# Two relational layers and two convolutions on a sparse graph: own rows transposed ahead, spare tiles gathered for two strips, weights loaded once

## The chip, the core and the metric

The kernel runs on one core of a Trainium2 chip. The metric is the device time of one execution in microseconds (us). Three runs of the kernel before gave 3594.67 us as the median, from 3593.5 to 3595.85 us. Engines are named as the profile names them: PE (TensorE matmul), PEld (its weight loads), DVE (VectorE), ACT (ScalarE), POOL (GpSimd) and SP (SyncE, which only issues transfers here).

## What is computed

The inputs are 50,000 node rows of 128 floats, 25,000 directed edges with one of nine types, and weights and biases. Cut to what matters:

```python
# two relational layers; s runs over 9 types x 2 directions, count = edges into a node
for l in range(2):
    agg = segment_sum(output[srcs], seg)                # sums of gathered rows
    hidden = output @ W[l][-1] + b[l][-1]               # the node's own row
    for s in order:
        hidden = 2 * (hidden + agg[s] @ W[l][s] + count[s] * b[l][s]) / max(count[s], 1)
    output = relu(hidden) if l == 0 else hidden
x1 = layernorm(x + output)
# two graph convolutions with self loops and 1/sqrt(degree) on both ends
h  = relu(conv(x1, W1, b1))
y  = layernorm(x1 + relu(conv(h, W2, b2)))
```

Since the loop over s is linear in hidden, an edge's row enters the result times one coefficient, and a node's own row times another (`cself`). The kernel works these out first and then only gathers, multiplies and scatters.

## The kernel before, in words

The program runs six stages in turn, each a block that starts only when the one ahead has ended on every engine: `build_slots` sorts the edges into slots, `build_scales` works out coefficients, `relational` runs as r1 and r2, `convolution` as k1 and k2. The nodes are cut into 131 strips of 384 (`NSLOT`; three blocks of 128, `BL` = 3). Each strip has five tiles of edge slots (`TILES`): 0, 1, 3 and 4 with 128 slots, cut in four groups of 32 that share a type, and the spare tile 2 with 64 slots of its own. What does not fit goes to a preliminary tile that is worked off once, ahead of strip 0, and comes back through the DRAM table `yspare`.

Each engine has one program in order, and semaphores tie the five together. Buffers are two or four strips deep (`QUAD` = 4); the strips run in a hardware loop, four to a turn (`each_strip_of`, L2332).

**A strip of `relational`** (L2344). POOL gathers the source rows tile by tile with indirect transfers, five to a strip (`strip`, L2522; the gather is L2519), up to four strips ahead. PE turns the tiles (`turn_a` for tiles 0 to 2, L2831; `turn_b` for 3 and 4), ACT copies them from PSUM (`copy_a`, `copy_b`), PE multiplies each group of 32 by its type's weights (`product_a`, `product_b`, L2849). The 128 results of a tile must then be weighted by their coefficients and cut into three bf16 pieces whose sum is the float (`pieces`, L2611, two DVE subtractions for tiles 0 to 2 and two for 3 and 4). PE adds them up by node: one matmul for each of five tiles and three pieces against a 0/1 matrix (`selections`, L2607, one DVE comparison for each tile; `scatter`, L2869) into one accumulator, which also takes the biases (`b9` against `c9`, L2918) and the node's own row times `wself` (L2926). ACT copies the accumulator (`hidden`), PE turns it back into rows (`unturn`, L2882), and it goes out by way of `outb`.

The two layers differ before the change. In r1 (`late` true) DVE adds the bias as it empties PSUM (`with_bias`, L2585) and ACT multiplies by the coefficient (`weighted`, L2744). In r2 (`late` false) PE puts the biases into PSUM with two matmuls ahead of product_a and one ahead of product_b (`bias_a`, `bias_b`, L2842 to L2847), and DVE multiplies by the coefficient as it empties PSUM (`products`, L2576). In r1 DVE copies the finished rows (`out`, L2640); in r2 it adds the residual there and takes mean and variance, ACT takes the root (`deviation`, L2763), DVE the reciprocal times 1/sqrt(degree) (`norm`, L2659), and ACT scales the rows (`normalize`).

**The own rows.** SP loads 384 rows (`xin`), ACT scales them by `cself` (`scaled`, L2736, three operations), PE turns them (`own_turn`, L2879, three transposes), ACT copies the result from PSUM (`own_turned`, L2742), and `wself` multiplies that. This is done in both layers, in every strip.

**A strip of `convolution`** (L2948). POOL gathers for two strips at once, two tiles each and one spare tile that both share (L3062, five gathers for two strips). DVE builds the 0/1 matrices and the pieces directly from the gathered rows (L3111, L3123, L3125), PE scatters them, adds the own rows by a transpose, and multiplies by the weights afterwards. In k2 DVE then adds the residual and takes mean and variance (L3133 to L3141), adds eps times the degree (L3144), ACT takes the root (L3209).

**The heads.** Each of the four stages begins by loading its weights and biases on SP, cutting the biases into bf16 pieces on DVE, and moving those pieces to other partitions with further transfers (`moved`; L2475, in the convolutions L3031). PE waits for all of them. The tail of `build_scales` cuts two tables of row factors into bf16 pieces (`rows16`), writes them with 18 transfers (L2045), after that writes the spare coefficients (`cspare`, L2048), which POOL then gathers (`precoef`, L2065).

Of the kernel before, what the change touches and what calls it, by code (L numbers as in the profile page):

```python
# [20 lines left out]
FP32 = mybir.dt.float32  # L21
# [11 lines left out]
R = 9  # L33
# [1914 lines left out]
def build_scales(nc, sh, dram, res):  # L1948
# [18 lines left out]
    with ExitStack() as ctx:  # L1967
# [43 lines left out]
        zero = t("zero", [P, sh.OUT])  # L2011
        cspare = t("cspare", [P, NSP])

# [11 lines left out]
        rows_ps, rows_sb, rows_out = sem("rows_ps"), sem("rows_sb"), sem("rows_out")  # L2025
        halves_ready, joint_in = sem("halves_ready"), sem("joint_in")
        coef_ready, coef_out, gate, zeroed = sem("coef_ready"), sem("coef_out"), sem("gate"), sem("zeroed")
        pre_in = res["landed"]["c"][0]

        with nc.Block() as block:  # L2030
            @block.sync
            def _(sp):
                sp.wait_ge(consts, 2)
                sp.dma_start(dram["yspare"][0:sh.OUT, :].rearrange("(p c) d -> p (c d)", p=P), zero[:, :]).then_inc(zeroed, 16)
# [6 lines left out]
                sp.wait_ge(rows_sb, 1)  # L2041
                for k in range(2):
                    for i in range(3):
# [25 lines left out]
            def _(v):  # L2069
# [11 lines left out]
                V.tensor_copy(iotab[:, :], iota[:, 0:W])  # L2081
                V.tensor_copy(f(identb), f(ident))
# [130 lines left out]
                v.sem_inc(rows_sb, 1)  # L2213

            @block.scalar
            def _(act):
# [8 lines left out]
                C.activation(sdeg[:, :], deg[:, :], ACT.Sqrt).then_inc(sd_ready, 1)  # L2225

            @block.tensor
            def _(pe):
# [52 lines left out]
                for k, s in enumerate((cself, sdeg)):  # L2281
                    for q in range(4):
                        ins = M.transpose(ps_q[0:RW, k, q * P:(q + 1) * P], s[:, q * RW:(q + 1) * RW], ident[:, :])
# [60 lines left out]
def relational(nc, sh, name, last, gathered, own, residual, to, weights, bias, dram, res):  # L2344

    NS = sh.NS
    iota, ident, pre, precoef = res["iota"], res["ident"], res["pre"], res["precoef"]
    idx, rw = res["idx"], res["rw"]
# [1022 lines left out]
```

## Time and profile before

| | |
|---|---|
| median of three runs | 3594.67 us |
| profiled execution, its own time | 3592.48 us |
| its span, first to last instruction | 3590.8 us |
| PE busy | 3096.4 us (86%) |
| DVE busy | 2630.6 us (73%) |
| POOL busy | 2172.7 us (61%) |
| ACT busy | 1774.9 us (49%) |

The profiled execution's time lies 1.7 us over its span and 2.2 us under the median of the runs. Busy time counts an instruction from its start to its end; instructions of one engine can overlap by a little, a PE matmul by half its length, so the distance from one start to the next tells more than the length. The time that POOL takes between two gathers is shown as idle time that ended by "issue": it waited for no one.

### The profile page before, as it was taken

How to read it: one execution, taken by the hardware profiler on the slowest of the kernel's cores; microseconds unless marked ns; L12 is line 12 of the kernel's file. 1: busy time of each engine (PE TensorE's matmuls, PEld its weight loads, DVE VectorE, ACT ScalarE, POOL GpSimd, SP SyncE). 2: the span in 40 equal slices, each digit the busy share in tenths (PEclk: the TensorE clock that was granted, in tenths of full speed). 3: DMA queues.
4: the chain of work that ended last, by engine and by line, in shares of the span. 5: the costliest groups of instructions: out<-in, count | busy, mean ns of one | idle time of the engine just before them, and what ended most of it. 6: DMA issues, size and time to landing. Idle time of an engine off the chain costs nothing. (4 is left out here: it accounts for less than half of the span.)

```text
span 3590.8 us, 93190 instructions
## 1 busy us (share of the span) xinstructions
PE 3096.4 (86%) x28479; PEld 1972.1 (55%) x28507; DVE 2630.6 (73%) x8290; ACT 1774.9 (49%) x4849; POOL 2172.7 (61%) x2208
## 2 busy tenths in 40 slices
PE   5685859569999999996999999999799997877777
PEld 4574648536666666663555555555455554444444
DVE  4648989747777777765888888888745554888888
ACT  3340024236666666662555555555433333666666
POOL 0177700067777777766776666666377775555554
PEclk9999955579999999997999999999899998999999
DMA  0000010034444444433444444444356665666665
GB/s 16 1 3 2 4 60 3 22 92 113 113 111 110 113 113 111 111 99 101 138 134 131 130 131 133 133 130 130 96 159 177 176 177 148 175 187 186 187 186 164
DMA packets 307155, 404.54 MB, mean 113 GB/s; under 512 B 81669, under 2 KB 274987, under 8 KB 306891
## 3 DMA queue, kind: packets, MB, share of 16 engines
q1 hardware_dynamic: 237035, 280.96, 24.1%
q0 software_dynamic: 69984, 121.88, 16.4%
q8 instruction: 72, 1.18, 0.1%
q14 instruction: 64, 0.52, 0.1%
HBM read 291.52 MB, written 110.96 MB: 112 GB/s over the span
## 5 line engine op out<-in xcount | busy, mean ns | idle before, releaser
L2519 POOL DMA_INDIRECT r_xg<-dram_h,n_idx x655 | 634.3, 968 | 269.0 <-issue 237.9
L2519 POOL DMA_INDIRECT r_xg<-in_x,n_idx x655 | 653.6, 998 | 199.6 <-issue 199.0
L2873 PE MATMUL r_ps_h<-r_sel,r_y 128*128 128x384 bf16 x2620 | 725.3, 326 | 0.3 <-DVE r_y L2617 0.2
L3062 POOL DMA_INDIRECT k_xg<-dram_hs,n_gi x328 | 314.8, 960 | 237.0 <-PE k_ps_h L3273 111.8
L2873 PE MATMUL r_ps_h<-r_sel,r_yr 128*128 128x384 bf16 x1310 | 427.4, 326 | 0.0
L2615 DVE TENSOR_TENSOR r_yr<-r_y 128x384 f32<-128x384 f32 (+1 forms) x524 | 257.8, 492 | 214.1 <-ACT r_y L2750 169.7
L3268 PE MATMUL k_ps_h<-k_sel,k_xg 128*128 128x384 bf16 (+1 forms) x786 | 260.0, 331 | 178.0 <-DVE k_x L3125 106.8
L3062 POOL DMA_INDIRECT k_xg<-dram_x,n_gi x328 | 318.4, 971 | 149.4 <-issue 93.3
L2609 DVE TENSOR_SCALAR r_sel<-r_iota,n_rw 128x384 bf16<-128x384 f16 x1310 | 354.4, 319 | 31.4 <-DVE r_outb L2640 30.2
L2873 PEld LDWEIGHTS r_ps_h<-r_sel,r_y 128*128 128x128 bf16 x2620 | 256.2, 98 | 211.9 <-DVE r_y L2617 69.3
L1555 POOL DMA_INDIRECT dram_slots<-b_recs,b_rowi x196 | 215.9, 1102 | 225.4 <-DVEq L1679 163.3
L2750 ACT ACTIVATE r_y<-r_yt,n_rw 128x128 f32<-128x128 f32 (+1 forms) x655 | 220.0, 392 | 148.2 <-DVE r_yt L2590 130.8
L3123 DVE TENSOR_TENSOR k_xh<-k_xg 128x384 f32<-128x384 f32 (+1 forms) x262 | 127.7, 488 | 205.6 <-DMA k_xg<-dram_x,n_gi 200.1
L2617 DVE TENSOR_TENSOR r_y<-r_yr 128x384 bf16<-128x384 f32 (+1 forms) x524 | 259.4, 495 | 18.1
L3185 ACT ACTIVATE k_ht<-k_ps_h 128x384 f32<-128x384 f32 x262 | 126.0, 481 | 293.7 <-PE k_ps_o L3256 255.6
L2729 ACT ACTIVATE r_tb<-r_ps_t 128x256 f32<-128x256 f32 x264 | 101.7, 385 | 333.2 <-PE r_ps_t L2839 333.0
L3268 PE MATMUL k_ps_h<-k_sel,k_xh 128*128 128x384 bf16 (+1 forms) x786 | 257.5, 328 | 0.0
L3268 PE MATMUL k_ps_h<-k_sel,k_x 128*128 128x384 bf16 (+1 forms) x786 | 257.3, 327 | 0.0
L2736 ACT ACTIVATE r_xc<-r_xin,n_rw 128x128 f32<-128x128 f32 x780 | 253.5, 392 | 0.0
L3268 PEld LDWEIGHTS k_ps_h<-k_sel,k_xg 128*128 128x128 bf16 (+1 forms) x786 | 75.9, 97 | 310.7 <-issue 212.9
L2223 ACT ACTIVATE d_hot_t<-d_ps_t 128x1024 bf16<-128x1024 bf16 x88 | 80.6, 968 | 327.6 <-PE d_ps_t L2250 327.6
L2926 PE MATMUL r_ps_h<-r_xt,r_wself 128*128 128x384 f32 x524 | 240.6, 541 | 0.0
(407 smaller groups left out, 6936.0 us busy)
## 6 DMA issues: line engine op xcount, KB each, us to landing
dram_h<-r_outb SPq DMA_DIRECT2D x131, 192.0 KB, 1.9
r_xin<-dram_h SPq DMA_DIRECT2D x131, 192.0 KB
dram_x<-r_outb SPq DMA_DIRECT2D x131, 192.0 KB, 1.9
k_xin<-dram_x SPq DMA_DIRECT2D x131, 192.0 KB, 2.9
dram_hs<-k_outb SPq DMA_DIRECT2D x131, 192.0 KB
k_xin<-dram_hs SPq DMA_DIRECT2D x131, 192.0 KB
k_xres<-dram_x SPq DMA_DIRECT2D x131, 192.0 KB, 2.5
r_xin<-in_x SPq DMA_DIRECT2D x130, 192.0 KB
```

Source lines behind the costliest of these rows:

```text
L1555: G.indirect_dma_start(dram["slots"], bass.IndirectOffsetOnAxis(ap=rowi[:, c:c + 1], axis=0), recs[:, c, :], None).then_inc(scattered, 16)
L2519: G.indirect_dma_start(to_, None, gathered[0:sh.N, :], bass.IndirectOffsetOnAxis(ap=at, axis=0)) \
L2609: V.tensor_scalar(sel[:, q % 2, c, :], iota16[:, :], at_of(rw, j)[:, c:c + 1], None, ALU.is_equal)
L2615: V.tensor_tensor(yr[:, h, tiles, :], y[:, q, tiles, :], upper(y[:, q, tiles, :]), ALU.subtract).then_inc(rest_of, 1)
L2617: V.tensor_tensor(y2[:, h, tiles, :], yr[:, h, tiles, :], upper(yr[:, h, tiles, :]), ALU.subtract).then_inc(done, 1)
L2736: ins = C.activation(xc[:, b * D:(b + 1) * D], xin[:, q, b * D:(b + 1) * D], ACT.Copy, scale=at_of(rw, j)[:, at:at + 1])
L2750: ins = C.activation(y[0:n, q, c, :], yt[0:n, q % 2, c, :], ACT.Copy, scale=at_of(rw, j)[0:n, TILES + c:TILES + c + 1])
L2873: ins = M.matmul(acc, piece, sel[:, h, c, :], start=False, stop=c == last_tile and k == 2)
L2926: M.matmul(acc, wself[:, :], xt[:, :], start=False, stop=False)
L3062: G.indirect_dma_start(xg[:, i % 2, c, :], None, gathered[0:sh.N, :], bass.IndirectOffsetOnAxis(ap=gi[:, i, c:c + 1], axis=0)).then_inc(do ...
L3123: V.tensor_tensor(xh[:, s, tiles, :], xg[:, s, tiles, :], upper(xg[:, s, tiles, :]), ALU.subtract).then_inc(rest_sb, 1)
L3268: M.matmul(acc, piece, sel[part, s, c, :], start=c == 3 * h and k == 0, stop=False)
```

## The change

It keeps what is computed and its precision scheme, and makes these edits:

- The own rows of r1 come in transposed, from an input `in_xt` that is laid out so before the launch. SP loads them (`load_own`), and also the factors of the strip, one row of `crow` copied to 128 partitions (`load_cb`). DVE multiplies the two (`own_scaled`). r1 also writes its result transposed and already scaled (`hidden_scaled` on DVE, `store_hc` on SP) to `h1t`, and r2 loads that straight as the operand of `wself`. `scaled`, `own_turn`, `own_turned` and their PSUM bank are gone in both layers.
- The spare tile is gathered in even strips only, 128 slots for two strips.
- r2 adds its bias late and weights on ACT as r1 does; `bias_a`, `bias_b` and `products` are gone. The bias of tiles 0 to 2 is one DVE operation where it was two.
- DVE's order in a strip is new: the bias of the next strip's tiles 0 to 2 comes ahead of the second `selections`. The finished rows of r1 are copied by ACT (`rows_out`).
- The variance: eps and the degree go in by ACT's bias and scale, in three small root operations for one, and the DVE operations ahead of and behind them (`rs2`, `var`) are gone.
- k2 takes the spare tile in float32, with a float32 selection matrix (`selp`) and one matmul, not in three bf16 pieces (`SPLIT`).
- All weights and biases of the four stages are loaded, cut and moved in `build_scales`: transfers on SP, the small operations on POOL. The memory of zeros is a quarter as large and written four times. `crow` is written from there; the spare coefficients go out ahead of the row factors, and these go in two halves.

The core of the diff:

```diff
 def build_scales
             def _(sp):
+                sp.wait_ge(cleared, 1)
+                for l in range(2):
...
+                sp.wait_ge(split, 1)
+                for k in range(3):
+                    for l in range(2):
+                        sp.dma_start(b9[3 * k:3 * k + 3, l, :], bsp[0:1, :, l, :]).then_inc(moved, 16)
...
                 sp.wait_ge(consts, 2)
...
+                sp.wait_ge(coef_ready, 1)
+                sp.dma_start(dram["cspare"][0:sh.OUT, :].rearrange("(q s) o -> q (s o)", q=SPARE),
+                             cspare[SPARE:P, :]).then_inc(coef_out, 16)
+                sp.wait_ge(crow_sb, 1)
+                sp.dma_start(dram["crow"][0, :].rearrange("(a r p) -> r a p", a=4, p=P),
+                             crow[:, :].rearrange("r (a p) -> r a p", a=4)).then_inc(crow_out, 16)
                 for k in range(2):
+                    sp.wait_ge(rows_sb, k + 1)
...
             def _(pool):
+                G.memset(bt[:, :, :, :], 0.0).then_inc(cleared, 1)
+                G.memset(b27[:, :, :, :], 0.0).then_inc(part, 1)
+                pool.wait_ge(w_in, 16 * 4)
+                G.tensor_copy(bsp[:, 0, :, :], bs[:, :, :]).then_inc(part, 1)
...
                 G.memset(zero[:, :], 0.0).then_inc(consts, 1)
 def relational
+                def load_cb(j, q):
+                    sp.dma_start(cb[:, q, :], dram["crow"][0:1, bass.ds(j * NSLOT, NSLOT)].to_broadcast([D, NSLOT])) \
+                        .then_inc(cb_in[q], 16)
+                def store_hc(j, q):
+                    sp.dma_start(dram["h1t"][:, bass.ds(j * NSLOT, NSLOT)], hc[:, q, :]).then_inc(hc_out[q], 16)
                     if more:
-                        sp.wait_ge(xc_sb, j + 1)
-                        move_rows(sp, sh, own, xin[:, q, :], j + QUAD, False, own_in[q])
                         sp.wait_ge(closed, j + 1)
+                        load_ysp(j + QUAD, q)
                         load_c9(j + QUAD, q)
-                        load_ysp(j + QUAD, q)
+                        load_own(j + QUAD, q)
+                        if not last:
+                            sp.wait_ge(hc_sb, j - 1)
+                            store_hc(k, qk)
+                            if whole or k + QUAD < NS:
+                                load_cb(k + QUAD, qk)
...
+                        elif q % 2 == 0:
+                            gather(xg[:, q, 2, :], joint[:, j // 2, 0:1], land_a[q])
+                def own_scaled(j, q, quad):
+                    v.wait_ge(own_in[q], quad * 16 + 16)
+                    v.wait_ge(cb_in[q], quad * 16 + 16)
+                    V.tensor_tensor(xt[:, q % 2, :], xin[:, q, :], cb[:, q, :], ALU.mult).then_inc(xt_sb, 1)
+                def hidden_scaled(j, q, quad):
+                    v.wait_ge(ht_sb, j + 3)
+                    V.scalar_tensor_tensor(hc[:, q, :], ps_h[:, q % 2, 0:NSLOT], 0.0, cb[:, q, :], ALU.max, ALU.mult).then_inc(hc_sb, 1)
...
                 def step(j, q, quad):
...
                     pieces(j, q, slice(0, 3), ya_up, ya_rest, ya_sb)
                     v.wait_ge(yb_ps, j + 2)
                     with_bias(1, yt[:, q % 2, :, :]).then_inc(yb_raw, 1)
...
                         norm(j - 2, (q - 2) % QUAD)
...
+                    if more:
+                        selections(j + 1, nxt, FIRST)
+                    if not last and (whole or j >= 1):
+                        hidden_scaled(j - 1, prv, quad0)
+                    pieces(j, q, slice(3, 5), yb_up, yb_rest, yb_sb)
+                    if last and (whole or j >= 1):
+                        out(j - 1, prv, quad0)
+                    if more:
+                        v.wait_ge(ya_ps, j + 3)
+                        with_bias(0, yt[:, nxt % 2, :, :]).then_inc(ya_raw, 1)
+                    if last and (whole or j >= 1):
+                        variance(j - 1, prv)
+                    if more:
+                        selections(j + 1, nxt, SECOND)
+                        if not last:
+                            own_scaled(j + 1, nxt, quad1)
...
-                    if not late:
-                        bias_b()
...
+                    if last:
+                        pe.wait_ge(own_in[q], quad * 16 + 16)
+                        M.matmul(acc, wself, xin[:, q, :], start=False, stop=False)
+                    else:
+                        pe.wait_ge(xt_sb, j + 1)
+                        M.matmul(acc, wself, xt[:, q % 2, :], start=False, stop=False)
                     pe.wait_ge(ya_sb, j + 1)
                     scatter(acc, q, FIRST, -1)
-                    if more and not late:
-                        bias_a()
...
-                        own_turn(j + 1)
+                        product_a(j + 1, nxt)
                     pe.wait_ge(yb_sb, j + 1)
                     scatter(acc, q, SECOND, TILES - 1).then_inc(closed, 1)
 def convolution
+    SPLIT = (0, 1) if last else (0, 1, 2)
-                        sp.dma_start(b27[9 * b + 3 * k:9 * b + 3 * k + 3, b, :], bsp[0:1, :, :]).then_inc(moved, 16)
+                        V.tensor_scalar(selp[:, s, :], iota[:, 0:NSLOT], at(2), None, ALU.is_equal)
-                    V.tensor_tensor(var[:, h, :], mv[:, h, :, 1], at_of(gs, j)[:, 2 * BL:3 * BL], ALU.add).then_inc(add_sb, 1)
+                    if 2 not in SPLIT:
+                        pe.wait_ge(land[1][s], quad * 16 + 16)
+                        M.matmul(acc, xg[half, s, 2, :], selp[half, s, :], start=False, stop=False)
-                pe.wait_ge(w_in, 32)
-                pe.wait_ge(moved, 16 * 3 * BL)
```

## Rows read from the trace of the kernel before

**Rows 1.** Busy time by stretch: r1, r2, k2 (start:end, length, engines, clock, DMA).

```profile
732.00:1622.00 890.00, 860.55 (x8556) 528.98 (x8556) 612.41 (x1715) 543.61 (x1574) 658.43 (x660) 0.98 0.41 108
1622.00:2590.00 968.00, 930.29 (x8952) 538.13 (x8952) 802.25 (x2898) 514.45 (x1443) 644.65 (x668) 0.97 0.45 127
3030.00:3590.80 560.80, 416.04 (x2489) 243.25 (x2489) 466.04 (x1908) 369.51 (x1048) 314.79 (x328) 0.97 0.62 178
```

**Rows 2.** ACT's copy of the accumulator, line by stage (duration, first and last start).

```profile
L2758 ACT ACTIVATE r_ht<-r_ps_h x131: 465/468/491, 767.5 to 1613.6; 128x384 f32<-128x384 f32 x131
L2758 ACT ACTIVATE r_ht<-r_ps_h x131: 468/485/491, 1669.4 to 2582.4; 128x384 f32<-128x384 f32 x131
L3185 ACT ACTIVATE k_ht<-k_ps_h x131: 491/491/493, 2611.9 to 3026.5; 128x384 f32<-128x384 f32 x131
L3185 ACT ACTIVATE k_ht<-k_ps_h x131: 464/468/492, 3052.9 to 3579.9; 128x384 f32<-128x384 f32 x131
```

**Rows 3.** Groups by line, 780 to 1600 us (r1): busy, mean ns, idle before.

```profile
L2519 POOL DMA_INDIRECT r_xg<-in_x,n_idx x630 | 629.4, 999 | 192.0 <-issue 192.0
...
L2750 ACT ACTIVATE r_y<-r_yt,n_rw 128x128 f32<-128x128 f32 x630 | 211.6, 392 | 143.5 <-DVE r_yt L2590 126.1 <-DVE r_yt L2589 9.9 <-PE r_ps_h L2873 0.6
...
L2615 DVE TENSOR_TENSOR r_yr<-r_y 128x384 f32<-128x384 f32 x252 | 123.9, 492 | 175.4 <-ACT r_y L2750 164.2
```

**Rows 4.** PE in one strip of r1, in order of time (start, length).

```profile
1202.92 0.55 PE L2879 MATMUL r_ps_x<-n_ident,r_xc 128*128 128x128 f32 x3
1203.31 0.33 PE L2873 MATMUL r_ps_h<-r_sel,r_y 128*128 128x384 bf16 x1
...
1205.79 0.91 PE L2926 MATMUL r_ps_h<-r_xt,r_wself 128*128 128x384 f32 x2
```

**Rows 5.** One strip of r2 in order of time: bias matmuls, turning back, residual.

```profile
2103.70 0.28 PE L2847 MATMUL r_ps_y<-r_b,r_q 12*128 12x256 bf16 x1
2103.82 0.32 PE L2918 MATMUL r_ps_h<-r_c,r_b 9*128 9x384 bf16 x1
...
2107.52 0.34 PE L2843 MATMUL r_ps_y<-r_b,r_q 12*64 12x384 bf16 x1
...
2107.79 0.55 PE L2886 MATMUL r_ps_o<-n_ident,r_ht 128*128 128x128 f32 x3
...
2108.38 0.56 DVE L2648 TENSOR_TENSOR r_z<-r_ps_o,r_xres 128x384 f32<-128x384 f32 x1 [0.41 <-PE r_ps_o L2886]
```

**Rows 6.** DVE in one strip of k2 in order of time.

```profile
3314.95 0.31 DVE L3141 BATCH_NORM_AGGREGATE k_mv<-k_stats 128x2 f32<-128x6 f32 x3
...
3315.62 0.78 DVE L3111 TENSOR_SCALAR k_sel<-k_iota,n_gi 128x384 bf16<-128x384 f16 x3
```

**Rows 7.** One line of the convolutions: DVE's first piece, shortest, median and longest ns.

```profile
L3123 DVE TENSOR_TENSOR k_xh<-k_xg x262: 406/539/560, 2600.6 to 3575.4; 128x384 f32<-128x384 f32 x66, 128x256 f32<-128x256 f32 x65
```

**Rows 8.** Page, costliest groups: the gathers of k2.

```profile
L3062 POOL DMA_INDIRECT k_xg<-dram_hs,n_gi x328 | 314.8, 960 | 237.0 <-PE k_ps_h L3273 111.8
```

**Rows 9.** Page, transfers: KB each, median us from issue to landing.

```profile
k_xin<-dram_x SPq DMA_DIRECT2D x131, 192.0 KB, 2.9
```

**Rows 10.** The heads of r1, r2 and k2 in order of time.

```profile
725.11 1.06 SPq L2448 DMA_DIRECT2D r_wall<-in_L_gnn_rgcn_weights  x2
...
742.40 0.96 PE L2834 MATMUL r_ps_t<-n_ident,r_xp 128*128 128x128 f32 x3 [45.81 <-DMA r_b<-r_bsp]
...
1621.81 1.02 SPq L2448 DMA_DIRECT2D r_wall<-in_L_gnn_rgcn_weights  x2
...
1642.19 0.96 PE L2834 MATMUL r_ps_t<-n_ident,r_xp 128*128 128x128 f32 x3 [27.50 <-DMA r_b<-r_bsp]
...
3041.37 6.24 SPq L3031 DMA_DIRECT2D k_b<-k_bsp  x9
```

**Rows 11.** `build_scales` in order of time: POOL's zeros, SP's row factors.

```profile
464.05 7.13 POOL L2060 MEMSET d_zero<- 128x8448 f32 x1
...
703.13 9.07 SPq L2045 DMA_DIRECT2D dram_rows<-d_rows  x18
```

More of the change, by code:

```diff
@@ L1945, with build_scales @@
 GS = 6
-def build_scales(nc, sh, dram, res):
+def build_scales(nc, sh, weights, biases, dram, res):
     NSP, TC = sh.NSP, sh.TCOLS
@@ L2341, in each_strip_of, with relational @@
         do(j, j % QUAD, j // QUAD)
-def relational(nc, sh, name, last, gathered, own, residual, to, weights, bias, dram, res):
+def relational(nc, sh, name, last, gathered, own, residual, to, l, dram, res):
     NS = sh.NS
-    iota, ident, pre, precoef = res["iota"], res["ident"], res["pre"], res["precoef"]
-    idx, rw = res["idx"], res["rw"]
-    late = not last
-    NSET = 3 if late else 5
+    ident, pre, precoef, joint = res["ident"], res["pre"], res["precoef"], res["joint"]
+    idx, rw, gs, iota16 = res["idx"], res["rw"], res["gs"], res["iota16"]
+    wall, wself, b9, bt = res["wall"][:, l, :, :], res["wself"][:, l, :], res["b9"][:, l, :], res["bt"][:, l, :, :]
+    NSET = 2 if last else 1
     sems = []
@@ L2762, in deviation @@
                     act.wait_ge(var_sb, j + 1)
-                    C.activation(sd[:, h, :], mv[:, h, :, 1], ACT.Sqrt, bias=eps[:, 0:1]).then_inc(sd_sb, 1)
+                    for b in range(BL):
+                        ins = C.activation(sd[:, h, b:b + 1], mv[:, h, b, 1:2], ACT.Sqrt,
+                                           bias=at_of(gs, j)[:, 2 * BL + b:2 * BL + b + 1], scale=at_of(gs, j)[:, BL + b:BL + b + 1])
+                    ins.then_inc(sd_sb, 1)
                 def normalize(j, q, quad):
@@ L2816, in _ @@
-                each_strip_of(act, sh, late_step if late else step)
+                        hidden(j - 1, (q - 1) % QUAD)
+                    if more:
+                        copy_a(j + 1, 2 * P if q % 2 == 0 else 3 * P)
+                    weighted(j, q, SECOND, yb_raw, yb_up)
+                    if last and (whole or j >= 2):
+                        normalize(j - 2, (q - 2) % QUAD, quad if q >= 2 else quad - 1)
+                    if not last and (whole or j >= 1):
+                        rows_out(j - 1, (q - 1) % QUAD, quad if q else quad - 1)
@@ L2996, in convolution @@
         ps_o = ps("ps_o", [P, 2, 512])
-        w_in, moved, consts, split, gate, chain = (sem(n_) for n_ in ("w_in", "moved", "consts", "split", "gate", "chain"))
+        consts, gate = sem("consts"), sem("gate")
         own_in, c9_in, res_in, st_out = (sems_of(n_, QUAD) for n_ in ("own_in", "c9_in", "res_in", "st_out"))
@@ L3353 @@
     rows = max(sh.NST * STRIP, ns.NSP * NSLOT)
+    turned = np.zeros((ns.NSP, P, BL, D), arrays["in_x"].dtype)
+    turned.reshape(-1, D)[0:n] = arrays["in_x"]
+    arrays["in_xt"] = np.ascontiguousarray(turned.transpose(3, 0, 2, 1).reshape(D, ns.NSP * NSLOT))
+    args.append(nc.dram_tensor("in_xt", arrays["in_xt"].shape, FP32, kind="ExternalInput").ap())
     dram = {
```

513 lines of the change are left out of this document (200 added, 313 removed).

## The prediction

> **What bounds the kernel now.** I read the busy time by stretch first, then the pace of each stage, then who waits for whom, then one strip of each loop in order of time. PE is busy for 860.55 of 890 us in r1 and 930.29 of 968 us in r2 [rows 1], but its instructions overlap, so I go by pace. 131 strips lie between the first and last copy of the accumulator, so a strip takes (1613.6 − 767.5)/130 = 6.51 us in r1, 7.02 in r2, 3.19 in k1 and 4.05 in k2 [rows 2].
>
> What sets each pace differs. In r1 POOL's 630 gathers take 999 ns each with 192.0/630 = 305 ns of issue between, and its idle time has no other releaser; five gathers make 5 × 1.304 = 6.52 us, just the pace [rows 3]. PE is as full: DVE waits for ACT for 164.2/126 = 1.30 us of every strip [rows 3], so DVE and ACT have room. In r2 DVE is busy for 802.25/131 = 6.12 of 7.02 us, and waits 0.41 us for PE's turned rows [rows 1, 5]: PE and DVE hold each other. In k2 DVE's sequence goes on without a gap that another engine ends [rows 6], and POOL waits for PE there [rows 8]: DVE is the bound.
>
> **r1.** Removed on PE: the own rows' three transposes, from 1202.92 to the next scatter at 1203.31, 0.39 us [rows 4]. On POOL: half a gather, 4.5 × 1.304 = 5.87 us. On ACT: the scaling and the copy behind the transposes go, one copy of 384 columns comes; it gets lighter. On DVE: the copy of finished rows goes to ACT; a product of the accumulator with the factors takes its place (0.56, as the residual's addition [rows 5]); one product of the own rows comes new, about 0.50 [an SBUF operation of that shape, rows 3]; the bias merges two operations into one. DVE's strip is 6.51 − 1.30 idle + 0.50, under 5.8 us, so it stays covered. The new order starts the bias ahead of the second selections, which covers the wait for ACT. The new pace is PE's: 6.51 − 0.39 = 6.12 us, above POOL's 5.87 and DVE's. That is 0.39 × 131 = **51 us**. Below 0.39 nothing but a bound elsewhere can push it; above it lies PE's own small waits, some 0.15 us.
>
> SP issues two more transfers per strip of 192 KB, the broadcast factors and the transposed result. 108 GB/s × 6.51 us = 703 KB, plus 393 KB, in 6.12 us is 179 GB/s, what k2 moves now at a share of 0.62 [rows 1]; I cost the bandwidth at nothing. SP's own issue time goes from four to six transfers a strip, some 2.4 of 6.12 us. Loading factors is the new wait: `load_cb` for strip j + 2 goes out only after strip j is closed, behind three loads and a store, and `own_scaled` stands in DVE's order ahead of the next pieces, for which PE's scatter waits. No row shows a broadcast of 1,536-byte rows landing; plain loads of that size take 2.9 us [rows 9]. I take 3 us, with 2 and 8 as ends (see the rivals).
>
> A rule bears on the gathers. The row is the mean of 999 ns in r1 against 960 in k2, where DVE is fuller [rows 3, 8], so no large price for DVE's company shows. I go by the rows: 1.304 us for each gather. The Trainium skill (SBUF — State Buffer, section "SBUF: two separate sides") says that VectorE and GpSimd share a pair of ports under an exclusive lock, also where VectorE reads two SBUF inputs while GpSimd reads SBUF, and that the loser blocks fully. By that rule, `own_scaled` would stop POOL for its 0.50 us in each strip; what that makes is the second rival.
>
> **r2.** PE loses the same transposes (0.39), the late bias matmul (2103.70 to 2103.82, 0.12) and the early pair (2107.52 to 2107.79, 0.27, and about 0.10 to drain ahead of it) [rows 5]: 7.02 − 0.88 = 6.14 us. DVE loses its 0.41 wait for PE; a small multiplication by 1/sqrt(degree) with its wait, and the wait between statistics and mean, which the bias now fills (in k2 one such operation with its wait costs 0.36 [rows 6]; I take 0.35 for both, no less than 0.2); and, where three products of PSUM become two additions, one operation's start, which I estimate at 0.2, between nothing and 0.36: 7.02 − 0.96 = 6.06. ACT takes over five weightings, 211.6/126 = 1.68 us in r1 and so about 1.0 for the three of tiles 0 to 2 [rows 3]; DVE has only mean and second selections to do meanwhile (0.31 and two of 0.26 [rows 6]), so with the hand-overs it idles about 0.25. DVE's ring is then the longest: 6.06 + 0.25 = 6.30 us. Three roots of one column replace one of three columns; a root can hardly take more than a weighting of 128 columns (0.39 [rows 3]), so at most 0.8 us more, and and ACT, busy for 514.45/131 = 3.9 us [rows 1], sheds the scaling and the copy of the own rows for the weightings: it has the room. Gain 0.72 × 131 = **94 us**; its ends are 0.88 (PE alone) and nothing, if DVE waits for ACT as long as in r1 now.
>
> **k1 and k2.** k1's loop keeps its five gathers for two strips; no change. In k2 the addition of eps goes: from the end of the aggregate at 3315.26 to the selections at 3315.62, 0.36 us a strip [rows 6]. In even strips the two piece operations shrink from 128x384 to 128x256, 0.539 to 0.406 us each [rows 7], 0.27 for two strips; the float32 selection costs more than the 0.26 of a 16-bit one [rows 6], at most 0.56 as an addition [rows 5]; I take 0.11 more for two strips. Together 0.36 + 0.135 − 0.055 = 0.44: 4.05 to 3.61 us. PE's float32 matmul of the spare tile lies between three bf16 ones (0.49, half of 0.33 each) and `wself` with its 0.91 [rows 4]; I take 0.75, as the next one overlaps its end. PE needs at most k1's 3.19, so about 3.19 + 0.26 = 3.45, and stays under DVE; POOL does with k1's pace as well. Gain 0.44 × 131 = **58 us**; its ends are 0.60 (PE alone) and 0.2, if ACT's three roots, which DVE's reciprocal waits for, come late.
>
> **The heads.** r1's block begins at 725.11; PE starts 17.3 us later, released by the moved bias pieces [rows 10]. Without these it waits for five gathers and their landing, 5 × 1.25 + 0.7 + 3 = 10 us; 7 us gained, and what follows hangs on POOL, which then goes straight on: 8. r2's wait is 20.4 us (1621.81 to 1642.19 [rows 10]): 10. In k1 and k2 nine transfers of 6.24 us stand ahead of PE [rows 10]: 6 each. The tail of `build_scales` is one line of 9.07 us for the row factors, then the coefficients, then POOL's gathers, until 725.11 [rows 10, 11]; the coefficients now go while DVE works and the first half of the factors earlier: 10 gained. Against that stands a new wait: the zeros that release DVE (`consts`) now queue on POOL behind the four small operations, and these behind 18 transfers on SP. Zeros took 464.05 to 471.18 [rows 11]; SP needs about 18 × 0.45 = 8 us, landing 2, POOL 3, and a quarter of the zeros 1.8: 480, while DVE comes to its wait at about 474: 6 us lost, between 3 and 10. The rest of the weights' 50 transfers hides under `build_scales`' DVE work. Sum of heads: 8 + 10 + 12 + 10 − 6 = **34 us**.
>
> **Sum.** 51 + 94 + 58 + 34 = 237 us. The profiled execution took 3592.48 us (span 3590.8), so 3355 by it; the median lies 2.2 above, so 3358.
>
> **The rivals.**
> *The ideal:* PE's remaining waits go as well, r1 5.95 and r2 6.15: 42 us more, 3316. For it: DVE's new order; against it: the ring DVE to ACT to DVE in r2.
> *POOL becomes the bound of r1,* as the rule on the port pair would have it: 5.87 + 0.50 = 6.37, 0.25 × 131 = 33 us back, 3391. For it: POOL had no slack at all in r1. Against: 960 ns beside a fuller DVE in k2.
> *A wait takes the place of r2's products:* DVE idles on ACT as r1 did, up to 1.30 us in place of 0.25. In full that costs 138 us (3496), half way 69 (3427). For it: ACT may still be normalizing another strip when the biased block is ready. Against: that stands ahead of a copy that waits for PE in any case.
> *Slower than before, by late factors in r1:* from the close of a strip, about 2.0 us of issue, the landing, 0.5 for the product, 1.2 for pieces (two of 0.49 and their hand-overs [rows 3]) and 4.0 of PE up to the close two strips later: two strips last landing + 7.7. That bites beyond 2 × 6.12 − 7.7 = 4.5 us and costs half a microsecond a strip for each further one. To lose all 237 us, r1 must reach 7.93 us, a landing of 8.2. Against it: 2.9 us in k1 at a high load [rows 9].
> That the change does nothing is excluded: the diff removes instructions that the rows show in every strip.
>
> **How the numbers follow.** A difference under 0.2% (7 us) can't be told from no change here. Chances: the forecast 0.54, the ideal 0.18, POOL 0.10, r2's wait 0.13, late factors 0.05 (0.04 of it slower than before, 0.01 at no change). So faster 0.95, same 0.01, slower 0.04. The range reaches from just under the ideal, 3310, over POOL's 3391 to half of r2's wait, 3430; r2's full wait and the late factors lie outside.
>
> **What would show it.** Right: paces of 6.1, 6.3, 3.2 and 3.6 us; no transposes of `xin`; POOL waiting for PE in r1; DVE with few waits in r2 and k2; r1's PE starting about 10 us into its block; DVE standing for some 6 us on `consts`. Wrong: DVE waiting for the `cb` load in r1; a gather's mean well over 1 us; DVE idle before the first piece in r2 by about 1 us; k2's PE waiting for no one.

## The result and the profile after

The changed kernel took 3446.19 us (median of four runs, 3434.52 to 3447.28) against 3594.09 us: a ratio of 0.9585, 95% interval [0.9573, 0.9597]. That is 148 us faster; the prediction said 237, and 3446 lies above its range. The profiled execution has a span of 3444.9 us.

The pace of each stage, from ACT's copy of the accumulator, as [rows 2] shows it before:

```profile
L2734 ACT ACTIVATE r_ht<-r_ps_h x131: 462/468/490, 757.6 to 1611.1; 128x384 f32<-128x384 f32 x131
L2734 ACT ACTIVATE r_ht<-r_ps_h x131: 462/467/469, 1655.2 to 2479.0; 128x384 f32<-128x384 f32 x131
L3120 ACT ACTIVATE k_ht<-k_ps_h x131: 490/490/494, 2503.0 to 2919.6; 128x384 f32<-128x384 f32 x131
L3120 ACT ACTIVATE k_ht<-k_ps_h x131: 463/467/491, 2938.4 to 3433.5; 128x384 f32<-128x384 f32 x131
```

Each line gives the first and the last of 131 copies, so its length over 130 is the pace, and the distance between two lines is a head. Against the prediction's sum:

| | before | after | change | forecast |
|---|---|---|---|---|
| up to r1's first copy | 767.5 us | 757.6 us | −9.9 | −12 |
| r1, 130 strips | 846.1 (6.51) | 853.5 (6.57) | **+7.4** | **−51** |
| r1 to r2 | 55.8 | 44.1 | −11.7 | −10 |
| r2 | 913.0 (7.02) | 823.8 (6.34) | −89.2 | −94 |
| r2 to k1 | 29.5 | 24.0 | −5.5 | −6 |
| k1 | 414.6 (3.19) | 416.6 (3.20) | +2.0 | 0 |
| k1 to k2 | 26.4 | 18.8 | −7.6 | −6 |
| k2 | 527.0 (4.05) | 495.1 (3.81) | **−31.9** | **−58** |

Six of the eight rows came within some 5 us of their forecast. Two did not: r1 missed by 58 us and k2 by 26, and these 84 are nearly all of the 89 us that are missing. What does the trace name there? First r1, waits over 760 to 1530 us (who stood for whom: us in all, times, the longest):

```profile
POOL r_xg L2549 <- issue: 232.6, 522, 5.6
...
DVE r_yt L2595 <- PE r_ps_y L2815: 92.5, 112, 3.4
...
DVE r_xt L2622 <- DMA r_cb<-dram_crow: 62.0, 77, 3.2
PEld r_ps_h L2885 <- DVE r_xt L2622: 41.2, 60, 2.9
```

DVE stands before `own_scaled` for the broadcast factors (`r_cb`), 62.0 us in the 117 strips of that stretch: 0.53 us a strip, the size of the miss (6.57 − 6.12 = 0.45). PE then stands before `wself`, which takes `own_scaled`'s result. One such strip in order of time:

```profile
1192.14 0.37 SPq L2479 DMA_DIRECT2D r_cb<-dram_crow  x1
...
1196.18 0.56 DVE L2622 TENSOR_TENSOR r_xt<-r_xin,r_cb 128x384 f32<-128x384 f32 x1 [0.63 <-DMA r_cb<-dram_crow]
...
1198.07 0.39 SPq L2479 DMA_DIRECT2D r_cb<-dram_crow  x1
...
1202.67 0.47 ACT L2734 ACTIVATE r_ht<-r_ps_h 128x384 f32<-128x384 f32 x1
...
1205.05 0.56 DVE L2622 TENSOR_TENSOR r_xt<-r_xin,r_cb 128x384 f32<-128x384 f32 x1 [3.04 <-DMA r_cb<-dram_crow]
...
1205.66 1.65 PE L2885 MATMUL r_ps_h<-r_xt,n_wself 128*128 128x384 f32 x2 [2.31 <-DVE r_xt L2622]
...
1207.10 0.53 PE L2836 MATMUL r_ps_h<-r_sel,r_y 128*128 128x384 bf16 x1
...
1213.91 0.47 ACT L2734 ACTIVATE r_ht<-r_ps_h 128x384 f32<-128x384 f32 x1
```

The load issued at 1192.14 is in use at 1196.18, 4.0 us later, and DVE had been ready for 0.63 us (since 3.4 us after the issue); the one issued at 1198.07 is in use 7.0 us later, and DVE had been ready since 3.9. The second wait costs more than its length: this strip lasts 1213.91 − 1202.67 = 11.24 us, where strips without a wait take 6.0. The granted clock in the same stretches tells why (start:end, length, busy time of PE, PEld, DVE, ACT, POOL, then the granted clock, DMA share and GB/s):

```profile
1199.00:1202.70 3.70, 3.70 (x39) 2.27 (x37) 2.35 (x7) 1.78 (x7) 2.88 (x3) 1.00 0.80 173
1202.70:1206.70 4.00, 1.69 (x19) 0.88 (x18) 1.61 (x4) 0.81 (x3) 2.92 (x3) 0.77 0.74 186
1206.70:1210.40 3.70, 3.70 (x12) 1.96 (x12) 2.22 (x7) 0.70 (x2) 0.00 (x0) 0.50 0.48 145
1210.40:1213.90 3.50, 3.50 (x34) 2.03 (x32) 1.48 (x4) 1.64 (x5) 1.54 (x2) 0.81 0.06 15
...
1211.00:1211.50 0.50, 0.50 (x10) 0.30 (x12) 0.00 (x0) 0.50 (x2) 0.00 (x0) 0.50 0.00 0
1211.50:1212.00 0.50, 0.50 (x20) 0.48 (x12) 0.00 (x0) 0.22 (x1) 0.00 (x0) 0.80 0.00 0
...
760.00:1530.00 770.00, 728.89 (x7201) 417.34 (x7200) 594.90 (x1524) 367.29 (x1054) 532.94 (x537) 0.98 0.62 170
...
2960.00:3420.00 460.00, 412.13 (x2182) 234.30 (x2180) 397.56 (x1637) 370.73 (x1210) 290.10 (x302) 1.00 0.71 200
```

PE stood for 2.3 us, up to 1205.66, and then ran at 0.50, which is 1.2 GHz, until some 1211.7: a matmul pair of `wself` took 1.65 us where [rows 4] has 0.91, a scatter 0.53 for 0.33. The stand of 2.3 and the half of these 6.0 us make 5.3, which is the 5.2 us that the strip lost.

In k2 (waits over 2960 to 3420 us) ACT stands for the residual rows, 0.6 us a strip:

```profile
POOL k_xg L3006 <- PE k_ps_h L3213: 90.5, 61, 2.6
...
ACT k_xr L3124 <- DMA k_xres<-dram_x: 73.3, 87, 2.3
...
DVE k_rs L3084 <- ACT k_sd L3145: 21.9, 40, 1.6
```

SP issues that load (`load_res`) only behind the store of the finished rows, which waits for ACT's `normalize` two strips back. So two strips cannot pass faster than the store's wait, the issues, the landing and ACT's work together: a ring, that is, a loop of waits that leads back to its own start. The chain that ended last shows one turn:

```profile
3201.74 3.18 DMA k_xres<-dram_x
...
3206.40 1.26 ACT k_outb L3155 x3
...
3209.30 3.19 DMA k_xres<-dram_x
```

The rows are 3.18 us on the way; ACT's work up to the end of `normalize` takes 2.75 (to 1.26 behind 3206.40), and SP's issues of the store, the count rows and the next residual load another 1.6: 7.56 us for two strips, 3.78 each. At 4.05 us the ring had slack, at 3.61 it has none.

### The profile page after: what moved, and what is told of

It is laid out like the page before. It is cut to its first block and busy times, and to the rows that moved or that the text cites. A ratio compares the mean times of both kernels' runs of the same rounds, so it can differ in the third digit from the quotient of the medians.

```text
span 3444.9 us, 90805 instructions
## 1 busy us (share of the span) xinstructions
PE 2975.5 (86%) x27040; PEld 1853.9 (54%) x27068; DVE 2577.1 (75%) x7869; ACT 1780.2 (52%) x5112; POOL 2051.0 (60%) x2081
## 5 line engine op out<-in xcount | busy, mean ns | idle before, releaser
L2726 ACT ACTIVATE r_y<-r_yt,n_rw 128x128 f32<-128x128 f32 (+1 forms) x1310 | 440.1, 392 | 527.6 <-DVE r_yt L2596 207.4
L2549 POOL DMA_INDIRECT r_xg<-in_x,n_idx x524 | 519.9, 992 | 240.1 <-issue 235.5
L2549 POOL DMA_INDIRECT r_xg<-dram_h,n_idx x524 | 506.7, 967 | 219.7 <-issue 212.1
L2609 DVE TENSOR_SCALAR r_sel<-n_iota,n_rw 128x384 bf16<-128x384 f16 x1310 | 387.8, 345 | 0.0
L3205 PE MATMUL k_ps_h<-k_sel,k_xg 128*128 128x384 bf16 (+1 forms) x655 | 216.2, 330 | 97.6 <-DVE k_x L3062 95.7
L3060 DVE TENSOR_TENSOR k_xh<-k_xg 128x256 f32<-128x256 f32 (+1 forms) x262 | 119.0, 454 | 212.2 <-DMA k_xg<-dram_x,n_gi 204.6
L2595 DVE TENSOR_TENSOR r_yt<-r_ps_y,n_bt 128x384 f32<-128x384 f32 x262 | 143.9, 549 | 114.2 <-PE r_ps_y L2815 107.2
L2815 PE MATMUL r_ps_y<-n_wall,r_ta 128*32 128x128 f32 x5280 | 226.5, 280 | 0.7 <-ACT r_ta L2714 0.7
L3192 PE MATMUL k_ps_o<-n_w_k,k_ht 128*128 128x128 f32 x1572 | 221.4, 278 | 3.1 <-ACT k_ht L3120 2.9
L3192 PEld LDWEIGHTS k_ps_o<-n_w_k,k_ht 128*128 128x128 f32 x1572 | 197.5, 193 | 5.9 <-ACT k_ht L3120 5.6
```

What stands on the lines that cost most here:

```text
L2549: G.indirect_dma_start(to_, None, gathered[0:sh.N, :], bass.IndirectOffsetOnAxis(ap=at, axis=0)) \
L2609: V.tensor_scalar(sel[:, q % 2, c, :], iota16[:, :], at_of(rw, j)[:, c:c + 1], None, ALU.is_equal)
L2726: ins = C.activation(y[0:n, q, c, :], yt[0:n, q % 2, c, :], ACT.Copy, scale=at_of(rw, j)[0:n, TILES + c:TILES + c + 1])
L2815: ins = M.matmul(out[k * CAP:(k + 1) * CAP, :], x[:, k * CAP:(k + 1) * CAP], wall[:, first_group + k, :], start=True, stop=True)
L3192: ins = M.matmul(ps_o[:, q % 2, b * D:(b + 1) * D], ht[:, b * P:(b + 1) * P], w[:, :], start=False, stop=b == BL - 1)
L3205: M.matmul(acc, piece, sel[part, s, c, :], start=c == 3 * h and k == 0, stop=False)
```

## The experiments

**The factors sooner (r1).** Two ways, one edit each in SP's order.

```diff
 # a strip sooner                      # same strip, first in line
+ sp.wait_ge(hc_sb, j)                 + sp.wait_ge(hc_sb, j - 1)
+ load_cb(j - 1 + QUAD, (q-1) % QUAD)  + load_cb(j - 2 + QUAD, (q-2) % QUAD)
  (behind load_own; the load           ahead of load_ysp, load_c9, load_own
  for j - 2 behind store_hc goes)      (the load behind store_hc goes)
```

> In r1 the load of the factors goes out one strip earlier, behind the same three loads; nothing else changes. Theory (late issue): r1 takes 6.57 us a strip because DVE waits for the factors (62 us in 77 strips), and a strip without that wait takes 6.01 us; with a strip more of lead the wait is near 0, r1 takes 6.05, 0.5 x 131 = 67 us less, so about 3379 us. Rival (bytes): the transfers of r1 are bound by bandwidth (share 0.61 to 0.63 of the DMA engines, the same bytes either way); then r1 stays at 6.5 us and the total at 3446, and another load or a gather is what is waited for.

> In r1 the factors are loaded for the same strip as now, but ahead of the spare rows, the count rows, the own rows and the store, so about 2.5 us sooner after the close (in the strip at 1202 us the issue stood 2.5 us behind the first load). Theory (late issue): waits shorter than 2.5 us go, the rare ones of 3 us keep about half a microsecond; r1 6.1 us a strip, 0.45 x 131 = 59 us less, about 3387. Rival (bytes): 3446, no change. If only the lead of a whole strip helps, the transfer is much longer than the 4 to 7 us that the strips at 1192 to 1205 us show.

Measured: 3363.9 us, ratio 0.9362 [0.9346, 0.9377], and 3366.15 us, 0.9372 [0.9353, 0.9390]. With a strip of lead no row of the waits names `r_cb` any more:

```profile
L2735 ACT ACTIVATE r_ht<-r_ps_h x131: 464/468/491, 757.9 to 1541.4; 128x384 f32<-128x384 f32 x131
L2735 ACT ACTIVATE r_ht<-r_ps_h x131: 463/468/471, 1586.7 to 2403.7; 128x384 f32<-128x384 f32 x131
```

```profile
760.00:1530.00 770.00, 770.00 (x7847) 448.71 (x7846) 639.48 (x1658) 399.96 (x1148) 567.14 (x574) 1.00 0.66 185
```

r1 takes 783.5/130 = 6.03 us with PE busy for all of it at full clock, and moves the same bytes at a higher rate: lateness, not bandwidth. The total fell by 82 us, 15 more than expected: 70 in r1 and 7 in r2 (6.28 for 6.34 us a strip), which the edit doesn't touch. The later runs that keep r2's gathers and orders as they are lie at 6.28 to 6.31 too; why the execution after the change took 6.34 stays unexplained.

**One row read 128 times, or other rows (r1).** The load keeps its late place.

```diff
- sp.dma_start(cb[:, q, :], dram["crow"][0:1, cols].to_broadcast([D, NSLOT]))
+ sp.dma_start(cb[:, q, :], own[:, cols])                       # 128 rows
+ sp.dma_start(cb[:, q, :], own[0:16, cols].unsqueeze(1).to_broadcast([16, 8, NSLOT]))   # 16 rows
```

> The factors' load keeps its place and its 192 KB, but reads 128 different rows (those of the own rows) in place of one row 128 times; the factors' values are left out by it, so the output is not the reference's. Theory (late issue, behind other transfers): a plain load of that size at that place lands as late, r1 stays at 6.5 us and the total at about 3446. Rival (the broadcast is slow of itself): the wait goes, r1 takes 6.05 to 6.1, about 3380 to 3387. Half of each would give about 3415.

> The change as it is (factors loaded late), but the factors' load reads 16 different rows 8 times each, where the change reads one row 128 times and the plain load read 128 rows once; the factors' values are left out by it, so the output is not the reference's. Theory (many reads of the same few bytes are what makes the broadcast land late): r1 as with the plain load, 6.2 us a strip, about 3390 us. Rival (any repeated read lands late, whatever the number of rows): r1 as after the change, 6.5 us, about 3440.

Measured: 3389.11 us, 0.9444 [0.9428, 0.9460], and 3392.36 us, 0.9439 [0.9424, 0.9453]. The wait of DVE with 128 rows, over 760 to 1530 us:

```profile
DVE r_xt L2622 <- DMA r_cb<-in_xt: 34.6, 78, 1.6
```

It stands as often as after the change (78 times for 77) but for half as long, and never over 1.6 us; r1 takes 6.19 us, with 16 rows 6.23. So of the 0.54 us that late factors cost, 0.34 to 0.38 went with the other source and 0.16 to 0.21 come from the place in SP's order. These shares hold to about 0.1, as r1 took 6.48 instead of 6.57 us in another execution of the same order (the next run). Repeating rows is not slow of itself: with 16 rows read 8 times each DVE waits 40.2 us, against 34.6 with 128. That it is the one row read 128 times is the likely reason, but not shown: both trials read `in_xt`, and no run reads one row of it, or several of `crow`. The expectation that a plain load would land as late fell.

**The residual rows sooner (k2).**

```diff
  load_own(j + QUAD, q)
+ sp.wait_ge(xr_sb, j)
+ load_res(j - 1 + QUAD, (q - 1) % QUAD)
...
- load_res(k + QUAD, qk)        # behind the store of strip k = j - 2
```

> In k2 the residual rows are loaded right behind the own rows, one strip earlier, instead of behind the store of the finished rows. Theory (late issue): k2 takes 3.81 us a strip because ACT waits for the residual rows (73 us in 87 strips of 2960 to 3420 us), and two strips hold the store's wait, the issue, the landing and ACT's work; with the earlier load DVE is the bound as forecast, 3.6 us, 0.2 x 131 = 26 us less: about 3420. Rival (bytes): k2 moves 200 GB/s at a share of 0.71, and loading sooner only moves the wait to the own rows or the gathers: 3446.

Measured: 3403.57 us, 0.9482 [0.9466, 0.9498].

```profile
L3123 ACT ACTIVATE k_ht<-k_ps_h x131: 464/491/492, 2920.8 to 3390.4; 128x384 f32<-128x384 f32 x131
```

k2 takes 469.6/130 = 3.61 us, the forecast to the digit, and no row of the waits names `k_xres`. The total fell by more than the 25 us of k2; in this execution r1 took 6.48 us and r2 6.30 against 6.57 and 6.34, so the rest is no part of the edit.

**Both at once.**

> The two earlier loads together: the factors of r1 one strip sooner, the residual rows of k2 one strip sooner. Theory (two separate late loads): the gains add up, as the stages don't overlap; r1 at 6.03 us and k2 at 3.61 us as in the two single runs, ratio to before 0.9585 - 0.0223 - 0.0103 = 0.926, about 3328 us. Rival (a shared bound, the DMA engines' share): the sum falls short by 10 us or more, and one of the two paces is above its single run's by 0.1 us.

Measured: 3342.0 us, 0.9306 [0.9293, 0.9319].

```profile
L2735 ACT ACTIVATE r_ht<-r_ps_h x131: 463/467/490, 757.0 to 1540.6; 128x384 f32<-128x384 f32 x131
...
L3124 ACT ACTIVATE k_ht<-k_ps_h x131: 464/490/493, 2862.1 to 3331.6; 128x384 f32<-128x384 f32 x131
```

The paces are those of the single runs, 6.03 and 3.61 us. The total is 14 us above the expected sum, which had counted the stray differences of the single runs' other stages as gains; the paces after the change give 0.54 × 130 + 0.20 × 130 = 96 us, and r2's stray difference 6 more: 3344. No shared bound shows.

**Five gathers to a strip again (r1, r2),** on top of both loads.

```diff
- if c != 2: gather(xg[:, q, c, :], idx[:, at:at + 1], ...)
- elif q % 2 == 0: gather(xg[:, q, 2, :], joint[:, j // 2, 0:1], land_a[q])
+ gather(xg[0:n, q, c, :], idx[0:n, at:at + 1], ...)       # n = 64 for tile 2
```

> On top of both earlier loads: in r1 and r2 the spare tile is gathered for each strip again (five gathers a strip, 64 rows of tile 2 each), undoing one part of the change. Theory (POOL's five gathers of 1.29 us were the bound of r1 beside PE): r1 goes from 6.03 to 6.45 us and r2 from 6.29 to 6.45, (0.42 + 0.16) x 131 = 76 us more than with both loads alone. Rival (PE and DVE alone set the paces, and the pairing of the gathers gave nothing): no change in either stage.

Measured: 3403.77 us, 0.9478 [0.9464, 0.9493], 62 us more. POOL's gathers in r1 (760 to 1590 us) and r2 (1650 to 2460 us): us busy, mean ns, idle before them:

```profile
L2550 POOL DMA_INDIRECT r_xg<-in_x,n_idx x639 | 627.5, 982 | 194.7 <-issue 192.3 <-PE r_ps_t L2807 2.1 <-PE r_ps_t L2802 0.3
...
L2550 POOL DMA_INDIRECT r_xg<-dram_h,n_idx x633 | 606.9, 959 | 192.9 <-issue 192.6 <-PE r_ps_t L2807 0.3
```

In r1 5 × (0.982 + 0.305) = 6.43 us, and its pace is 6.44; in r2 5 × 1.264 = 6.32, and its pace is 6.34. So without the shared gather r1 would have gained almost nothing from the transposes. In r2 it costs 0.05 only; the expectation had taken r1's longer gathers there.

**Three pieces for the spare tile again (k2),** on top of both loads: `SPLIT = (0, 1, 2)`.

> On top of both earlier loads: k2 gathers and splits its spare tiles into three bf16 pieces again, in place of one float32 matmul (undoes that part of the change in k2). Theory (DVE's work is k2's bound, and the part is worth 0.135 - 0.055 = 0.08 us a strip as forecast): k2 3.61 to 3.69 us, 10 us more than with both loads alone. Rival (k2 is now bound by PE or by ACT's ring): no change, or less, as PE's float32 matmul pair of 0.91 us goes for three bf16 ones.

Measured: 3347.99 us, 0.9322 [0.9308, 0.9336].

```profile
L3124 ACT ACTIVATE k_ht<-k_ps_h x131: 464/468/492, 2864.6 to 3336.7; 128x384 f32<-128x384 f32 x131
```

3.63 us for 3.61: this part is worth 0.02 us a strip, a quarter of the forecast, 2.6 us in all. It is hardly clear of chance, since the other runs with the early residual load and k2 otherwise unchanged lie between 3.59 and 3.61; nor can the total's 6 us be told from none by the intervals. The rest of k2's gain shows in DVE's order: from the start of the aggregate to the selections it needed 0.67 us before [rows 6], and with both loads early it needs 0.24.

```profile
3103.99 0.31 DVE L3082 BATCH_NORM_AGGREGATE k_mv<-k_stats 128x2 f32<-128x6 f32 x3
3104.23 0.42 DVE L3050 TENSOR_SCALAR k_selp<-n_iota,n_gi 128x384 f32<-128x384 f32 x1
```

**DVE waits for POOL's iota alone (scales).** After the change DVE stood for the zeros for 12.25 us, twice the forecast and outside its bounds (3 to 10). The first line is from the kernel before:

```profile
463.99 9.21 DVE L2080 CAST d_iotar<-n_iota 128x3840 bf16<-128x3840 f32 x1 [7.14 <-issue]
...
463.81 3.12 DVE L2134 CAST d_iotar<-n_iota 128x3840 bf16<-128x3840 f32 x1 [7.16 <-issue]
...
464.86 2.74 POOL L2103 MEMSET n_b<- 27x768 bf16 x1
...
474.84 0.60 POOL L2105 CAST d_bsp<-d_bs 1x512 bf16<-1x512 f32 x1 [7.24 <-DMA d_bs<-in_L_gnn_b]
...
478.71 1.86 POOL L2114 MEMSET d_zero<- 128x2112 f32 x1 [0.15 <-POOL d_bsp L2111]
480.70 0.28 DVE L2144 MEMSET d_dcol<- 128x264 f32 x1 [12.25 <-POOL d_zero L2114]
...
487.57 0.50 DVE L2158 CAST d_a<-d_wi 128x660 f32<-128x660 int32 x1
```

The zeros were done at 480.6, as forecast (480). DVE came to its wait at 468.5 and not at 474, because its cast took 3.12 us, where before, beside POOL's zeros of 7.13 us [rows 11], it took 9.21. So the wait was longer than forecast and the loss was not: before, the first `d_dcol` began at 473.92, now at 480.70, 6.8 us later, against the 6 of the sum.

```diff
- v.wait_ge(consts, 2)
+ v.wait_ge(consts, 1)
```

> On top of both earlier loads: in the scales' stage DVE waits only for POOL's iota, not for its zeros (count 1 in place of 2; DVE reads no zeros). Theory (the wait for the zeros, 12.25 us in the trace after, lies on the path to r1): 12 us less than with both loads alone, DVE's first memset at about 468 in place of 480.7 us, r1's first strip sooner by as much. Rival (DVE beside POOL's small operations takes longer: the cast took 9.21 us beside the zeros before, 3.12 without): only some 5 us less. Second rival (the path to r1 runs through another engine's work): no change.

Measured: 3332.91 us, 0.9278 [0.9265, 0.9291], 9 us less than with both loads alone; r1's first copy stands at 748.9 for 757.0 us. POOL's small operations now run beside DVE's:

```profile
467.44 0.28 DVE L2144 MEMSET d_dcol<- 128x264 f32 x1
...
474.52 1.28 POOL L2107 TENSOR_TENSOR d_bsr<-d_bs,d_bsp 1x512 f32<-1x512 f32 x1
474.72 1.45 DVE L2158 CAST d_a<-d_wi 128x660 f32<-128x660 int32 x1
```

DVE's cast takes 1.45 us beside POOL's subtraction and 0.50 without, so part of the 12 us goes back: between theory and first rival. The Trainium skill (SBUF — State Buffer, section "SBUF: two separate sides") says that a GpSimd instruction which starts first keeps the shared pair of ports to its end, and that a VectorE operation in a two-port mode waits until then. The trace fits that: the cast ends at 476.17, 0.37 us behind the subtraction (475.80). No run shows in which mode the cast works.

**r2's bound.** Four kernels on top of both loads; each of the last three adds one step to the run before.

```diff
 # 1: selection of tile 2 behind the variance
- selections(j + 1, nxt, FIRST)         ->  FIRST[0:2]
- selections(j + 1, nxt, SECOND)        ->  FIRST[2:] + SECOND
 # 2 (with the count of the scales' stage): PE
  scatter(acc, q, FIRST, -1)
+ product_a(j + 1, nxt)
  unturn(j - 1)
  turn_b(xg[:, nxt, :, :])
- product_a(j + 1, nxt)
 # 3: DVE
+ with_bias(0, yt[:, nxt % 2, :, :])
  out(j - 1, prv, quad0)
- with_bias(0, yt[:, nxt % 2, :, :])
 # 4: ACT: copy_b(j) behind weighted(j, q, FIRST, ...), not at the end of strip j - 1
```

> On top of both earlier loads: in r2 the selection of tile 2 moves from ahead of the second pieces to behind the variance, where DVE now waits 0.57 us a strip for ACT's weighting. Theory (DVE's ring sets r2's pace, PE alone needs 6.14 us): most of 0.27 us comes back, until PE bounds it: 6.29 to 6.14, 0.15 x 131 = 20 us less than with both loads alone. Rival (PE sets r2's pace already): no change, DVE waits elsewhere. Second rival (the second pieces then come to their weighting too soon): DVE's wait for ACT only changes place, no change or slower.

> Both earlier loads, the wait for one count in the scales' stage, the selection of tile 2 moved, and new: in r2 PE takes the first products of the next strip right behind the first scatters, ahead of the turn back (0.49 us) and the second turned rows (0.38 us). Theory (r2's strip is one ring through four hand-overs: products 0.85, biased block 0.54, weighting 0.98, two pieces 1.12, scatters 1.48 and the two turns, 6.2 us with the gaps; so PE waits for DVE and DVE for ACT at once): the ring loses 0.87 us, PE's own work bounds it, 6.23 to about 6.03, 0.2 x 131 = 26 us less than with the selection moved alone; with the 9 us of the scales' stage about 3300 us in all. Rival (DVE's own sequence is the bound): pace stays at 6.2, about 3326. Second rival (the turn back, now later, makes DVE's residual addition late): slower than 6.2.

> As the run before with the products ahead, and in r2 DVE adds the bias to the first products ahead of the residual addition of the strip before, which stood in its way (1.08 us of wait for the turn back in each strip). Theory (r2's strip is a ring through PE, DVE, ACT and back, and the order of each engine decides how long it is): the ring now holds products, bias, weighting, pieces and scatters, 5.2 us with gaps; PE's work bounds r2 at about 6.03, so 0.2 x 131 = 26 us less than with the selection moved alone, about 3300 us in all. Rival (DVE's own sequence, 5.6 us busy and 0.25 of waits, or ACT's, is the bound): 6.2, about 3326. If the residual addition is late next: between 6.2 and 7.1, 3326 to 3443.

> As the run with the bias ahead (6.60 us a strip in r2), and ACT weights the first tiles ahead of the copy of the second turned rows, for which it stood 0.88 us in every strip. Theory (r2's strip is a ring through PE, DVE, ACT and back; each run so far freed two of the three orders and the third held it): now all three take the ring's work first, DVE's wait for PE's products and PE's wait for the pieces go, and PE's own work bounds r2 at 6.03 to 6.1: 0.5 x 131 = 65 us less than with the bias ahead, about 3308 us, 18 less than the best so far. Rival (DVE's or ACT's own sequence bounds r2 at 6.2 whatever the order): about 3326. Second rival (the second products now wait for the copy of the second turned rows): between 6.2 and 6.6.

Measured: 3335.54 us, 0.9282 [0.9270, 0.9295]; 3443.21, 0.9586 [0.9573, 0.9599]; 3373.08, 0.9389 [0.9376, 0.9402]; 3373.4, 0.9383 [0.9370, 0.9396]. r2's paces: 6.23, 7.15, 6.60 and 6.59 us, against 6.29. The moved selection took DVE's wait for ACT from 69.5 to 41.0 us (1600 to 2380 us), but the pace fell by 0.06 only. With the products ahead, DVE's residual addition stood for the turn back (1.08 us), and the bias, next in DVE's order, came after that:

```profile
2002.48 0.56 DVE L2637 TENSOR_TENSOR r_z<-r_ps_o,r_xres 128x384 f32<-128x384 f32 x1 [1.08 <-PE r_ps_o L2847]
...
2003.67 0.54 DVE L2596 TENSOR_TENSOR r_yt<-r_ps_y,n_bt 128x384 f32<-128x384 f32 x1
```

With all three orders changed, PE still stands for the pieces (the first line is from the waits over 1600 to 2400 us: in 121 strips, so in each):

```profile
PEld r_ps_h L2839 <- DVE r_y L2618: 122.4, 121, 1.1
...
2003.69 0.56 DVE L2596 TENSOR_TENSOR r_yt<-r_ps_y,n_bt 128x384 f32<-128x384 f32 x1 [0.44 <-PE r_ps_y L2818]
...
2004.16 0.55 DVE L2637 TENSOR_TENSOR r_z<-r_ps_o,r_xres 128x384 f32<-128x384 f32 x1
...
2004.40 0.98 ACT L2727 ACTIVATE r_y<-r_yt,n_rw 128x128 f32<-128x128 f32 x3 [0.91 <-DVE r_yt L2596]
...
2005.81 0.80 DVE L2610 TENSOR_SCALAR r_sel<-n_iota,n_rw 128x384 bf16<-128x384 f16 x3
...
2006.53 0.54 DVE L2616 TENSOR_TENSOR r_yr<-r_y 128x384 f32<-128x384 f32 x1
```

From the bias at 2003.69 to the pieces at 2006.53 DVE works through addition, statistics, mean and three selections, 2.8 us, while the weighting was done at 2005.4. So what comes between in DVE's own order sits in the ring instead of beside it. My theory that freeing the order would leave PE as the bound fell. As these rows read, DVE's order bounds the ring, at 6.2 with the best order tried; no run has taken these operations out from between, so that is argued and not shown. Whether another order reaches the 6.03 that the expectations took for PE stays open.

**The best version:** both loads, the one count and the moved selection.

> Both earlier loads, the wait for one count in the scales' stage and the selection of tile 2 moved, in PE's order as the change has it. Theory (three separate gains): paces 6.03, 6.23, 3.19 and 3.6 us, 9 + 8 us less than with both loads alone (3342): about 3325, ratio 0.925 to 0.926. Rival: the gains share a bound and the sum falls short by 5 us or more.

Measured: 3326.72 us, 0.9263 [0.9250, 0.9275]: 119 us under the change as it was made and 265 under the kernel before, with paces of 6.03, 6.23, 3.19 and 3.59 us.

## Why the prediction was right and wrong

- **r1: the step that failed.** The term "51 us" had PE right: without the wait r1 takes 6.03 us, a little under the 6.12. It rested on "I take 3 us" for the landing of the factors, from the plain loads of [rows 9]. From issue to use they took 4.0 and 7.0 us, and the allowance, worked out as 4.5 us, was 3.4 to 3.9 us in the strips shown, since DVE comes to `own_scaled` sooner than I had it. The wait cost 0.54 us a strip, 70 us in all. So the late-factors rival was the mechanism, with 0.05 of chance. Its price of "half a microsecond a strip" for a microsecond had no term for PE's clock, which made 3.0 of the 5.2 us in the strip shown. Over the whole of r1 it is less: the granted clock is 0.98 against 1.00 without the wait, which I estimate at 0.02 × 6.57 = 0.13 of the 0.54 us.
- **k2: a step that was missing.** DVE as the bound at 3.61 was right, as the early load shows: with both loads DVE's waits in k2 (2880 to 3320 us) name no other engine. But I took the residual rows as hidden, for they were at 4.05 us; the lower end of 0.2, for ACT's roots coming late, looked at the wrong late thing. The ring of store, load and ACT was there in SP's order to be added up; it made 2 × 3.81 us. That the early load then gives 3.61 to the digit is partly luck, as the point on k2's spare tile shows.
- **Bandwidth at nothing:** right. With the loads sooner r1 moves 185 GB/s and k2 212 (2940 to 3380 us), and no wait in these stretches names a load that SP issues.
- **r2:** 6.34 for 6.30, right in size; its split was off. DVE waits 0.57 us a strip for ACT (1670 to 2460 us) rather than 0.25, so its own work was less than the 6.06 taken; that the two errors cancel is luck.
- **k2's spare tile:** 0.08 us forecast, 0.02 measured. So nearly all of k2's gain is the addition of eps, which gave 0.43 in the strip shown for the forecast's 0.36; the two errors nearly cancel.
- **Heads:** 34 forecast, 34.7 measured up to k2's first copy. In them the wait on `consts` was 12.25, not 6, but against the kernel before it lost 6.8; waiting for one count gave 9.
- **POOL as r1's bound through the port pair:** not so. With the factors a strip sooner PE is busy throughout r1. One gather that ran beside `own_scaled` in the kernel after took 1.31 us (at 1213.31) and the one ahead of it 0.94, so there is a price. But over 760 to 1530 us the 574 gathers take 567.14 us, 0.99 each, and with 0.305 of issue 4.5 of them make 5.8 us, under PE's 6.03.

## What to carry to other kernels

When a change makes a stage faster, add up again every ring that was slack at the old pace, above all those that pass through a queue and a transfer: issue place, landing, the work behind it, divided by the strips of lead. Give a load all the lead that its buffers allow: both misses here were one strip of lead that cost no memory. And a change of order on one engine of a ring only pays if the others' orders let it through.

## What the runs showed of the hardware

- A transfer of 192 KB that reads one row of 1,536 bytes 128 times landed later, and less evenly, than one that reads 128 or 16 rows of another table: the wait for it was 62.0 us in 77 times (longest 3.2) against 34.6 in 78 and 40.2 in 85 (longest 1.6 in both) at the same place.
- After PE stood for 2.3 us, the granted clock was 0.50 (1.2 GHz) for the 6.0 us that followed, so that a strip became 5.2 us longer.
- A DVE cast of 128x660 took 1.45 us beside a POOL subtraction on one partition, 0.50 us alone; one of 128x3840 took 9.21 us beside POOL's zeros of 128x8448 and 3.12 us beside two smaller ones (128x1280 and 27x768).
